# Preparing the weights inside the block of the windowed attention

**Profiler page.** One profiled execution on the slowest core, in us unless ns is written; L12 is line 12 of the kernel. 1 busy time (PEld: TensorE's weight loads), 2 busy tenths in 40 slices (PEclk: granted clock), 3 DMA queues, 4 the chain that ended last, 5 costly groups with the idle time before them and its releaser, 6 DMA issues. The chain is left out here.

```text
span 2206.0 us, 46644 instructions
## 1 busy us (share of the span) xinstructions
PE 1993.0 (90%) x13983; PEld 1734.1 (79%) x13983; DVE 1654.6 (75%) x4149; ACT 1435.2 (65%) x3594; POOL 894.6 (41%) x1610
## 2 busy tenths in 40 slices
PE   2799999999999993799999998899999968699997
PEld 1588888888888873678888887788888857588885
DVE  3577878888887764788888886788888857444668
ACT  2577777777777762488788884788788833245452
POOL 1444444444544330044454540454544423550505
PEclk7899999999999985999999999999999975899999
DMA  3100000101000005400000000000000021153635
GB/s 128 30 16 16 25 25 21 35 6 35 26 21 25 6 21 172 143 1 0 0 0 0 0 0 1 1 0 0 0 0 0 0 71 66 77 170 109 205 116 167
DMA packets 66377, 95.66 MB, mean 43 GB/s; under 512 B 7472, under 2 KB 56496, under 8 KB 66096
## 3 DMA queue, kind: packets, MB, share of 16 engines
q1 hardware_dynamic: 60080, 76.97, 10.7%
q0 software_dynamic: 6144, 16.79, 2.4%
HBM read 51.00 MB, written 38.54 MB: 41 GB/s over the span
## 5 line engine op out<-in xcount | busy, mean ns | idle before, releaser
L391 POOL TENSOR_SCALAR wa_prob<-wa_prob,wa_rinv 128x192 f32<-128x192 f32 x512 | 236.9, 479 | 418.1 <-DVE wa_rinv L566 418.0
L1098 ACT CAST la_pThi<-la_b_t 128x512 fp32r<-128x512 f32 x512 | 291.8, 588 | 138.0 <-PE la_b_t L1414 130.0
L1169 DVE TENSOR_TENSOR la_pTlo<-la_b_t,la_pThi 128x512 fp32r<-128x512 f32 x520 | 346.5, 684 | 43.2 <-ACT la_pThi L1098 40.1
L1037 POOL TENSOR_SCALAR la_prob<-la_prob,la_rinv,la_level 128x1024 f32<-128x1024 f32 x256 | 305.8, 1206 | 78.8 <-DVE la_rinv L1280 78.8
L1271 DVE TENSOR_REDUCE la_nmax<-la_b_s 128x1 f32<-128x1024 f32 x256 | 311.4, 1217 | 21.9 <-PE la_b_s L1403 21.8
L1414 PE MATMUL la_b_t<-la_ident,la_prob 128*128 128x128 f32 x2048 | 302.1, 276 | 12.0 <-DVE la_pTlo L1169 5.6
L1111 ACT ACTIVATE la_prob<-la_b_s,la_nmax 128x1024 f32<-128x1024 f32 x256 | 288.5, 1127 | 8.4 <-DVE la_nmax L1271 5.3
L1414 PEld LDWEIGHTS la_b_t<-la_ident,la_prob 128*128 128x128 f32 x2048 | 233.7, 140 | 64.7 <-DVE la_pTlo L1169 36.8
L1423 PE MATMUL la_b_o<-la_pThi,la_v_st 128*128 128x256 f32 x1024 | 270.1, 297 | 0.0
L1423 PE MATMUL la_b_o<-la_pTlo,la_v_st 128*128 128x256 f32 x1024 | 254.5, 282 | 0.0
L464 ACT ACTIVATE wa_prob<-wa_prob,wa_nmax 128x192 f32<-128x192 f32 x512 | 229.4, 452 | 8.1 <-DVE wa_nmax L558 6.6
(11 more groups left out here) (331 smaller groups left out, 5302.9 us busy)
## 6 DMA issues: line engine op xcount, KB each, us to landing
x_sorted<-la_zeros SPq DMA_DIRECT2D x10, 1024.0 KB
ex_arena<-x_sorted SPq DMA_DIRECT2D x80, 128.0 KB, 2.2
y_sorted<-ex_arena SPq DMA_DIRECT2D x80, 128.0 KB
ex_arena<-in_experts SPq DMA_DIRECT2D x9, 768.0 KB, 4.1
wa_xa<-in_x SPq DMA_DIRECT2D x8, 512.0 KB, 4.0
wa_v_st<-wa_v_st SPq DMA_DIRECT2D x16, 256.0 KB
wa_xr<-in_x SPq DMA_DIRECT2D x8, 512.0 KB, 3.4
x_scratch<-wa_xr SPq DMA_DIRECT2D x8, 512.0 KB, 2.6
```

The costliest lines, as they stand in the source:

```text
L391: x = nc.gpsimd.tensor_scalar(p, p, rinv[:, r, hd:hd + 1], 1.0, ALU.mult, ALU.mult)
L1037: nc.gpsimd.tensor_scalar(p, p, rinv[:, h:h + 1], level[:, h, j:j + 1], ALU.mult, ALU.mult).then_inc(S["pn"], 1)
L1098: nc.scalar.copy(pT[0][:, 4 * j:4 * j + 4, h % 2, :], b_t[j % 2][:].rearrange("p (k n) -> p k n", k=4)).then_inc(S["thi"], 1)
L1169: return nc.vector.tensor_tensor(out, psum, hi.bitcast(F32), ALU.subtract)
```

**Timings so far.**

- median of 3 runs: 2211.26 us (2204.49 to 2212.66)
- profiled execution, its own time: 2207.73 us
- its span in the profile: 2206.0 us
- mean granted TensorE clock: 0.947
- busy, share of the span: PE 90%, PEld 79%, DVE 75%, ACT 65%, POOL 41%

**Computes.**

```python
mod = (_silu(L0_c) @ L0_wmod).reshape(2, 6, 1, -1)          # shift, scale, gate of two stages
sa, ca, ga, sb, cb, gb = (mod[:, i] for i in range(6))
ga = (2 * (ga >= 0) - 1) * jnp.maximum(jnp.abs(ga), 0.25)   # gb in the same way
h = _layernorm(x) * (1 + ca) + sa                           # x: (2, 2048, 256) float32
x = x + ga * windowed_attn(h, Wq, Wk, Wv, Wo)               # 16 heads of 64, window of 64 back
h = _layernorm(x) * (1 + cb) + sb
x = x + gb * ffn(h, ...)     # a second attention, then 8 experts, 2 for each token
```

**Change tried.** The two blocks become one. The buffers of the raw weights (`raw`, `raw_o`, `late`, `gate_abs`, and the modulation's own) are laid over buffers that the attention fills later (`kk`, `qq`, `pT`, `half`, `o_sum`, `oT`, `xr`, `gated`), and the modulation uses the two banks of the scores. `homes_free` is the wait that keeps the shared buffers until the weights are split and the late rows are stored. `begin_counts` and the barriers around it go. The first chunk's tokens are loaded ahead of the weights, and each engine's `begin` mixes the two kinds of work. Six memsets of the start become five, as `mask0` is no longer cleared. The silu waits for `c` alone.

```diff
+        shared_from = [nc.sbuf_base]
         kk = ...; qq = ...; pT = ...; half = ...; o_sum = ...; oT = ...; xr = ...; gated = ...
-        begin_counts(nc, [S[n] for n in PER])
...
+        def homes_free(eng):
+            eng.wait_ge(s_lo, len(weights))
+            eng.wait_ge(s_g2, 5)
+            eng.wait_ge(s_rows, 16)
...
             load_x(counts(sp, 0), 0)
+            mload(sp)
+            for i in range(4):
+                sp.dma_start(raw[:, i * 1536:(i + 1) * 1536], ...).then_inc(s_w[i], 16)
+            sp.dma_start(raw_o[:], ...).then_inc(s_w[4], 16)
+            sp.wait_ge(s_g2, 5)
+            sp.dma_start(A["rows"], late[:]).then_inc(s_rows, 16)
...
             def begin(need, g):                     # gpsimd
                 root(need)
+                pool.wait_ge(s_bc, 2 * NB)
                 for t in range(CT):
                     modulate(need, 0, t)
+                homes_free(pool)
...
             def begin(need, g):                     # scalar
-                act.wait_ge(S["init"], INIT)
-                for k in range(KD):
-                    h_hi(need, 0, k)
+                mscalar(act)
+                for i, (src, (hi, lo)) in enumerate(weights):
+                    if i == 2:
+                        for k in range(KD):
+                            h_hi(need, 0, k)
+                    act.wait_ge(s_w[i], 16)
+                    nc.scalar.copy(hi, src).then_inc(s_hi, 1)
+                    if i == 0:
+                        mscalar_rows(act)
+                homes_free(act)
...
             def begin(need, g):                     # vector
+                dve.wait_ge(s_m, 4)
                 moments(need)
                 variances(need)
+                mvector_wide(dve)
                 inverse_roots(need)
                 normalise(need)
-                dve.wait_ge(S["init"], INIT)
-                for k in range(KD):
-                    h_lo(need, 0, k)
+                mvector(dve)
+                dve.wait_ge(s_bc, n_bc)
+                floor_gate(nc, dve, bc[:, 2, :, :], gate_abs[:], s_g)
+                for i, (src, (hi, lo_part)) in enumerate(weights):
+                    if i == 2:
+                        for k in range(KD):
+                            h_lo(need, 0, k)
+                    if i == 4:
+                        dve.wait_ge(s_late, n_late)
+                        floor_gate(nc, dve, late[:, 2, :, :], gate_abs[:], s_g2)
+                    dve.wait_ge(s_hi, i + 1)
+                    nc.vector.tensor_tensor(lo_part, src, hi.bitcast(F32), ALU.subtract).then_inc(s_lo, 1)
+                homes_free(dve)
...
             def out_proj(need, i):                  # tensor
                 need("olo", i + 1)
+                pe.wait_ge(s_lo, 5)
...
             def begin(need, g):
+                mtensor(pe)
+                pe.wait_ge(s_id, 2)
                 for k in range(KD):
                     h_transposes(None, need, k)
+                pe.wait_ge(s_bc, n_bc)
+                pe.wait_ge(s_late, n_late)
+                pe.wait_ge(s_lo, 4)
```

More of the change, by code:

```diff
@@ L10 @@
+import math
 from contextlib import ExitStack
@@ L82, in __exit__, with modulation_rows @@
             self.nc.all_engine_barrier()
-def modulation_rows(nc, sems, block_name, ctx, A, rows, row, plus_one, on_vector):
-    sb = lambda n, s, d: ctx.enter_context(nc.sbuf_tensor(block_name + n, s, d))
+def modulation_rows(nc, sems, block_name, sb, ps, A, rows, row, plus_one, on_vector):
     c_raw = sb("c_raw", [P, KD, NB], F32)
@@ L91, in modulation_rows @@
     wmod = sb("wmod", [P, KD, len(rows), D], F32)
-    ps = [ctx.enter_context(nc.psum_tensor(f"{block_name}mod_ps{i}", [P, 512], F32)) for i in range(2)]
+    s_c = sems.take(block_name + "mod_c")
     s_in, s_silu, s_wide, s_mm, s_out, s_late = (
@@ L97, in load @@
     def load(sp):
-        sp.dma_start(c_raw[:], A["cT"]).then_inc(s_in, 16)
+        sp.dma_start(c_raw[:], A["cT"]).then_inc(s_c, 16)
         for j, row in enumerate(rows):
@@ L102, in scalar @@
     def scalar(act):
-        act.wait_ge(s_in, 16 * (1 + len(rows)))
+        act.wait_ge(s_c, 16)
         nc.scalar.activation(c_silu[:], c_raw[:], ACT.Silu).then_inc(s_silu, 1)
@@ L113, in tensor @@
         pe.wait_ge(s_wide, 1)
+        pe.wait_ge(s_in, 16 * len(rows))
         n = 0
@@ L125, in tensor, with vector_wide @@
                 n += 1
-    def vector(dve):
+    def vector_wide(dve):
         dve.wait_ge(s_silu, 1)
@@ L131, in vector @@
                               ).then_inc(s_wide, 1)
+    def vector(dve):
         n = 0
@@ L138, in vector @@
                 n += 1
-    return load, scalar, scalar_rows, tensor, vector, (s_out, first), (s_late, NB * len(rows) - first)
+    return load, scalar, scalar_rows, tensor, vector_wide, vector, (s_out, first), (s_late, NB * len(rows) - first)
 def floor_gate(nc, dve, gate, size, s_g, on=None):
@@ L178, in windowed_attention @@
         bc = sb("bc", [P, 3, NB, D], F32)
[L181 to L251, removed]
@@ L254, in windowed_attention @@
         xa = sb("xa", [P, CT, D], F32)
-        xr = sb("xr", [P, CT, D], F32)
         stats = sb("stats", [P, CT, 6], F32)
@@ L260, in windowed_attention @@
         minus_half = sb("minus_half", [P, CT], F32)
-        gated = sb("gated", [P, 2, D], F32)
         newton = sb("newton", [P, CT], F32)
@@ L266, in windowed_attention @@
         v_st = sb("v_st", [P, CT + 1, H1, P], F32R)
-        kk = [sb(f"kk{i}", [P, 2, WIN + CH], F32R) for i in range(2)]
         k_halo = sb("k_halo", [P, HP, 2, WIN], F32R)
-        qq = [sb(f"qq{i}", [P, 2, CH], F32R) for i in range(2)]
         RING = 2 * CT
@@ L274, in windowed_attention @@
         rinv = sb("rinv", [P, RING, 2], F32)
+        shared_from = [nc.sbuf_base]
+        kk = [sb(f"kk{i}", [P, 2, WIN + CH], F32R) for i in range(2)]
+        qq = [sb(f"qq{i}", [P, 2, CH], F32R) for i in range(2)]
         pT = [[sb(f"pT{i}{s}", [P, 2, CT * KW], F32R) for s in ("hi", "lo")] for i in range(2)]
@@ L278, in windowed_attention, with first_home @@
         oT = [sb(f"oT{s}", [P, CH], F32R) for s in ("hi", "lo")]
+        xr = sb("xr", [P, CT, D], F32)
+        gated = sb("gated", [P, 2, D], F32)
+        def first_home(n, shape, dtype):
+            at = shared_from[0]
+            shared_from[0] = at + -(-4 * math.prod(shape[1:]) // 64) * 64
+            assert shared_from[0] <= nc.sbuf_base
+            return nc.alloc_sbuf_tensor_at("wa0_" + n, shape, dtype, offset=at)
         b_x = [bank("b_x0"), bank("b_x1")]
@@ L293, in windowed_attention @@
                    mask=1, res1=CT, res2=CT, out=16, bn2=CT, ag2=CT, mvc=1)
-        begin_counts(nc, [S[n] for n in PER])
-        INIT = 6
+        INIT = 5
+        raw = first_home("raw", [P, KD * 3 * H1 * DH], F32)
+        raw_o = first_home("raw_o", [P, HP * D], F32)
+        late = first_home("late", [P, 3, NB, D], F32)
+        gate_abs = first_home("gate_abs", [P, NB, D], F32)
+        s_hi, s_lo, s_id, s_m, s_g, s_g2, s_rows = (sems.take("wa0_" + n) for n in ("hi", "lo", "id", "m", "g", "g2", "rows"))
+        s_w = [sems.take(f"wa0_w{i}") for i in range(5)]
+        row = lambda j, b: bc[:, j, b, :] if j < 3 else late[:, j - 3, b, :]
+        mload, mscalar, mscalar_rows, mtensor, mvector_wide, mvector, (s_bc, n_bc), (s_late, n_late) = modulation_rows(
+            nc, sems, "wa0_", first_home, b_s, A, (0, 1, 2, 3, 4, 5), row, (False, True, False, False, True, False), 3)
+        weights = [(raw[:, i * 1536:(i + 1) * 1536],
+                    [w[:].rearrange("p k n -> p (k n)")[:, i * 1536:(i + 1) * 1536] for w in wqkv]) for i in range(4)]
+        weights.append((raw_o[:], [w[:].rearrange("p h n -> p (h n)") for w in wo]))
+        def homes_free(eng):
+            eng.wait_ge(s_lo, len(weights))
+            eng.wait_ge(s_g2, 5)
+            eng.wait_ge(s_rows, 16)
         block = ctx.enter_context(nc.Block())
@@ L312, in need @@
                 if g * PER[name] + n > 0:
-                    eng.wait_ge(S[name], START + g * PER[name] + n)
+                    eng.wait_ge(S[name], g * PER[name] + n)
             return need
@@ L352, in _ @@
             load_x(counts(sp, 0), 0)
+            mload(sp)
+            for i in range(4):
+                sp.dma_start(raw[:, i * 1536:(i + 1) * 1536],
+                             A["wqkv"].rearrange("p k n -> p (k n)")[:, i * 1536:(i + 1) * 1536]).then_inc(s_w[i], 16)
+            sp.dma_start(raw_o[:], A["wo"].rearrange("p h n -> p (h n)")).then_inc(s_w[4], 16)
+            sp.wait_ge(s_g2, 5)
+            sp.dma_start(A["rows"], late[:]).then_inc(s_rows, 16)
             sp.wait_ge(S["init"], INIT)
@@ L356, in _ @@
                     load_x(counts(sp, g + 1), g + 1)
+                if g == 0:
+                    homes_free(sp)
                 value_halo(counts(sp, g), 0)
@@ L362, in _ @@
             store(counts(sp, NG), NG)
-            sp.wait_ge(S["out"], START + 16 * NG)
+            sp.wait_ge(S["out"], 16 * NG)
```

(15 more changed lines are left out.)

**Forecast.** One chain bounds the first 70 us while TensorE mostly waits. The first K takeover moves from 68.50 to near 41.5 us, 27 us earlier, and the later pipeline is unchanged: 2211 minus 27 gives 2184 us, range 2175 to 2194.

**Effect.** Run time went down by 1.1%.

| | before | after |
|---|---|---|
| median (runs) | 2211.39 us (4) | 2185.39 us (4) |
| lowest to highest | 2204.49 to 2212.66 | 2182.76 to 2190.93 |
| span of the profiled execution | 2206.0 us | 2180.9 us |
| mean granted TensorE clock | 0.947 | 0.952 |

The ratio of after to before is 0.9892, with a 95% interval of 0.9864 to 0.992: 26.0 us less by the medians and 23.9 by the means.

What follows compares the result with a forecast made beforehand.

Steps and rivals of the forecast that it cites:

- Two causes: Entry: 11 us go to the store's landing and barriers, 22 us to the tokens' chain, which would run under the first.
- What is saved ahead reaches the end undiminished: After the first 70 us TensorE is busy at full clock, so the saving there should reach the end whole.
- The strongest way to the other side: Steady pipeline: moved buffers cost 60 us over 8 chunks, less 27 saved, giving 2244 us; slower by over 0.5%: chance 0.02.
- ScalarE may write K only when the late rows have landed: First K takeover: 2.7 us of gate arithmetic on VectorE, then 3.3 us of store, put it near 41.5 us.
- The later pipeline is the same work: Behind the first K takeover nothing changes, so 68.50 minus 41.5, 27 us, comes off 2211 us.
- The tokens' load ahead of the weights costs 1.3 us: Start: 512 KB of tokens cost at most 3.8 us, taken as 1.3; ScalarE's second copy starts at about 25, not 23.59.
- the split of the tokens then takes 4 us: Both engines stop for the tokens' split, whose halves share one bank; 4 us as before, ending near 31 us.

**Why the prediction was right, and which terms were off.**

The kernel became 26.0 us faster by the medians because the start, where one chain of waits bounds it and TensorE mostly waits, was shortened in two places: the boundary between the two blocks went, and the first tokens are now prepared while the weights are. The first K projection was taken over at 40.81 us instead of 68.50, and the first store of the attention's result left at 187.5 us instead of 213.5. The forecast was 27 us and 2184 us; 2185.39 was measured. The mechanism was right. That the number came so close is in part luck, as terms of 1 to 2 us were off in both directions.

- *Two causes: 11 us from the store of the late rows to the next load, and the tokens' chain hidden under the weights.* Right, and shown by taking them apart. With one block but the tokens prepared behind the weights, the kernel took 2204.41 us, 8.2 less than its runs of before; with the tokens prepared under the weights but the store's landing, the counters and the barrier kept, 2194.7 us, 17.9 less. The kept boundary again took 11 us, 2.9 of them for the landing and 7.3 in the barrier behind the 46 counters. At the first store the two parts came to 8.5 and 16.1 us, of 26.0 for both at once.
- *What is saved ahead reaches the end undiminished.* Right from the first scores on: 25.9 us there, 26.0 at the first store, and from the first store to the end it is 1992.5 us before and 1993.4 after, where a second profile of the kernel before has 1996.1. The strongest way to the other side, moved buffers that slow the steady pipeline, did not happen: 100 us of it hold 779 products, 97.88 us busy before and 97.85 after.
- *ScalarE may write K only when the late rows have landed, near 41.5 us.* The wait was right: K was taken over at 40.81, released by that store, and with the rows in another buffer, so that K need not wait for their store, it came 0.03 us behind the last subtraction of the weights instead of 2.03. The 41.5 came from terms that partly cancelled. TensorE began the first projection at 34.12 us, where about 35 was forecast, and from the store's issue to K it took 4.2 us instead of the 3.3 taken from the landing before.
- *The later pipeline is the same work, so all of K's 27 us are kept.* This is the term that was put at nothing and was not. Of 27.7 us at K, 25.9 were left at the first scores (73.60 to 47.69). After the change TensorE does its first two projections early and then waits 3.29 us for K's takeover. The values and the second K projection that follow, from 42.28 to 47.69, ran at a granted clock of 0.50, which is 1.2 GHz. Before the change TensorE was busy from 65.54 us on, at 0.50 up to 69.00, and had reached 1.00, which is 2.4 GHz, when it came to the values at 70.27. With idle TensorE given 54 products of filling the clock stayed at 1.00, and the stretch from K to the scores took 5.20 us instead of 6.88.
- *The tokens' load ahead of the weights costs 1.3 us, so ScalarE's second copy of a weight part starts near 25 us, and the split of the tokens then takes 4 us.* Neither was so. That copy started at 23.17 us, 0.4 earlier than before. The first product of the modulation started at 10.31 us, against 10.41 and 11.54 in two profiles of the kernel before, so the load cost nothing there that can be told from the spread. The delay came later, at the gate arithmetic on VectorE, which now runs while GpSimd modulates the tokens: from its first instruction to the first subtraction of the weights it took 4.74 us instead of 2.72, and that subtraction began at 22.91 instead of 21.31. So VectorE came to the tokens only at 26.77, and their split took 5.2 us (24.53 to 29.76). With the tokens put behind the weights, and GpSimd idle at the gate, the same stretch on VectorE took 2.72 us again.

**What to carry to other kernels.**

Where a short kernel stage prepares and the next one waits, look in the timeline for the gap between the last useful instruction of the one and the first of the other. Here it was 11 us, and the first work that it held up, the tokens' load, statistics and normalisation, did not depend on the preparation: laying dead buffers over buffers filled later let both stages stand in one block and replaced a barrier by waits on single results. Count the gain at the event from which everything else hangs, here the first takeover of K, and then look one step on. Here TensorE waited 3.29 us there and its next products ran at half clock, and the wait for the next chunk's load stood only 0.3 us away.

**What the runs showed of the hardware.**

Raising 46 counters from TensorE and the barrier behind them held the queue that issues transfers for 7.3 us, in the kernel before and again where the boundary was kept. The barrier that ends the block, with no counters ahead of it, held it for 0.2 and 0.3 us.

The load of 512 KB landed 3.4 us after its issue where it went out alone at 46.17 us before the change, and 5.0 to 5.5 us after it in the four kernels that issued it right behind the 768 KB store. Where two copies of 256 KB were issued right after it, with the barriers kept, it took 5.7 us.

VectorE and GpSimd held each other up. In the timeline before, the five instructions of the gate take 0.43 or 0.69 us each with GpSimd idle. After the change VectorE shows them so:

```profile
18.17 0.82 DVE L149 TENSOR_SCALAR wa_gate_abs<-wa_bc 128x512 f32<-128x512 f32 x1
19.02 1.09 DVE L151 TENSOR_TENSOR wa_gate_abs<-wa_gate_abs,wa_bc 128x512 f32<-128x512 f32 x1
```

and GpSimd, in the same microseconds:

```profile
18.78 0.79 POOL L364 TENSOR_TENSOR wa_xa<-wa_xa,wa_bc 128x256 f32<-128x256 f32 x1
19.53 1.17 POOL L362 TENSOR_TENSOR wa_xa<-wa_xa,wa_bc 128x256 f32<-128x256 f32 x1
```

Each VectorE instruction is about 0.40 us longer, and GpSimd's grow from 0.72 us alone to as much as 1.17. In the kernel with one block but the tokens behind the weights, where GpSimd is idle at the gate, VectorE's are back at 0.43 and 0.69 us. The Trainium skill, "SBUF — State Buffer", section "SBUF: two separate sides", says that the two engines share one pair of ports: where VectorE reads two inputs from SBUF against a GpSimd instruction that reads it, or runs in a mode that uses two ports, whichever engine starts first holds the pair for its whole instruction and the other waits. The trace agrees in that both grew, by no more than one instruction of the other; it does not show the lock itself, nor in which mode VectorE ran.
